# State products of a Mamba-2 tile issued one step earlier, between gate and hs projection, in one PSUM bank

## The chip, the cores and the metric

The kernel runs on one core of one Trainium2 chip. The metric is device time in microseconds; lower is better. The five engines run their own instruction streams and meet at semaphores: TensorE (PE, with its weight loads shown as PEld), VectorE (DVE), ScalarE (ACT), GpSimd (POOL) and SyncE (SP), which issues the transfers. The median of three runs before the change is 1638.9 us (1638.72 to 1639.86).

## The reference, cut to what matters

The program is a layernorm, a Mamba-2 block and a residual, then a layernorm, a linear layer with routed low-rank experts and a residual. Two sequences of 512 tokens, width 512; 128 heads of 64 channels, 8 groups, chunks of 128 tokens. Around the change it is the Mamba-2 scan:

```python
proj = hidden_states @ in_proj_w.T
gate, hBC, dt = jnp.split(proj, [INTER, INTER + CONV_DIM], axis=-1)
hBC = jax.nn.silu(conv4(hBC) + conv_b)                 # hs, Bx, Cx
X = hs * dt[..., None]
Y_diag = jnp.einsum('bclhs,bcshp->bclhp', M, X)         # M = (C.B) * decay within the chunk
decay_states = jnp.exp(A_cs[..., -1:] - A_cs)
states = jnp.einsum('bclhn,bclhp->bchpn', Bc * decay_states, X)
new_states = carry_over_chunks(states, exp(A_last))
Y_off = jnp.einsum('bclhn,bchpn->bclhp', Cc, prev_states) * sdo[..., None]
y = (Y_diag + Y_off) + D * hs
normed = group_rmsnorm(y * silu(gate)) * norm_weight
return normed @ out_proj_w.T
```

Names are shortened here (`conv4` and `carry_over_chunks` stand for the convolution and for the recurrence over chunks).

## The kernel before

Per sequence `b` there is a first part (`bc_steps`: B, C, dt and decay tables), and then 64 tiles of two heads (128 channels by 512 tokens), which run through a software pipeline. `steps` calls `step(tq, tp, ta, tx, tb, tc)` for k from -2 to 64, with the tiles k+4, k+3, k+2, k+1, k, k-1. Each engine has its own `step`, written out by hand, and that order is what the engine executes. Nothing is scheduled by a planner.

What one tile goes through, with the step's name of the tile:

- `tp`: `project_hs` (PE, 12 matmuls in the reduced fp32r format, high and low halves, `bank_a`, line 982).
- `ta`: ScalarE's first tap `u` (L531), three more taps on VectorE (`tap`, L754), silu to `hs` (L591); `project_gate` (PE, 12 fp32r matmuls, `bank_c`, L982) and its silu `sg` (`gate_copy`, L537); the two scans `fall` (`fall_off`, VectorE L806).
- `tx`: four transposes of `hs` (PE, L991, into `bank_c`), ScalarE's scaled copies `x_dec` (6, for the state) and `x_dt` (8, for the diagonal part), both L545; the mask products `m_t` (`mix`, VectorE L811).
- `tb`: the state products B^T x_dec of chunks 0 to 2 (`project_input`, PE L1103), chunk 0 into `bank_c`, chunks 1 and 2 into `bank_b`; ScalarE copies chunk 0 to `state` (L553, semaphore `state_first`), VectorE's `carry` (L796) makes chunks 1 and 2; the diagonal part (`y_diag`, PE L1115, 64-column stationary operands, `bank_d`); the carried state times C (`project_state`, PE L1124, `bank_b`); then y on VectorE (L836, L846, L852, L859) and its fp32r halves.
- `tc`: the output projection (`project_out`, PE L1139 to L1141, 12 fp32r matmuls into `acc`); after each eighth tile the sums of squares (L1149) and the join of the group.

So TensorE's order in a step is: state products(tb), y_diag(tb), transposes(tx), carried state(tb), output projection(tc), gate(ta), hs(tp). The first four are full fp32: a 128x128 matmul is recorded as two rows (a transpose as one). At the last two tiles of a sequence `ta` is gone: then `y_diag` comes ahead of the state products, and the transposes of the next layernorm (`norm_columns`, L991 `xn`) stand among the rest. POOL makes the low halves of the weights (`wlo`, L370, after `hs_pe`), and SyncE issues `fade_row` for a tile after the scans of the tile two before (`fall_done`).

The waits of TensorE that the change touches:

```python
done(pe, "sgate", tb.i + 1)      # in project_input: bank_c was read by gate_copy
done(pe, "state_first", tb.i)    # ahead of the transposes: bank_c's chunk 0 was copied
done(pe, "state_done", ...)      # in project_state: the carry is made
```

## Time and profile before

| what | value |
|---|---|
| median of 3 runs | 1638.9 us |
| the profiled execution, its own time | 1638.6 us |
| its span, first to last instruction | 1636.9 us |
| TensorE busy | 1622.0 us (99%) |
| VectorE, ScalarE, GpSimd busy | 86%, 67%, 42% |
| TensorE's granted clock | full (2.4 GHz) over the span |
| chain that ended last | 93% TensorE, 4% VectorE |
| a step in the middle of a sequence | 11.16 us |

The span is what the profiler saw between first and last instruction; the 1.7 us to the run's own time lie around it. Matmuls are pipelined: a row's duration is longer than the distance to the next row's start, and that distance (the pitch) is what a matmul costs. All working below is done in starts.

### The profile page before, as it was taken

The numbers are of one execution on the slowest core, as the hardware profiler recorded it, in microseconds if no ns is written. First come the engines' busy times: TensorE is split into PE (matmuls) and PEld (weight loads), VectorE is DVE, ScalarE is ACT, GpSimd is POOL, SyncE is SP. The second block draws the span as 40 slices with busy tenths as digits, with TensorE's granted clock in tenths as the row PEclk, the third lists the DMA queues.
The fourth block names the chain that finished last, engine by engine and source line by source line (L and its number), as shares of the span: only waits on it lengthen the run. The fifth ranks groups of instructions, "written<-read, shape, count | busy, mean of one in ns | idle before, by whom it ended". The sixth has DMA issues, their size and how long they took to land.

```text
span 1636.9 us, 29105 instructions
## 1 busy us (share of the span) xinstructions
PE 1622.0 (99%) x9728; PEld 1359.8 (83%) x9728; DVE 1399.8 (86%) x2383; ACT 1095.7 (67%) x2975; POOL 690.1 (42%) x431
## 2 busy tenths in 40 slices
PE   8999999999999999999999999999999999999999
PEld 6888888888888888888788888888888888888876
DVE  6888888889898888888878888889989888898886
ACT  6577666767667676666567767667666666677661
POOL 3254434444444344344334443444534444444340
PEclk9999999999999999999999999999999999999999
DMA  4455444444454444453125544544445444444321
GB/s 143 123 158 139 131 135 143 130 130 147 123 139 142 123 144 121 140 148 117 41 87 170 147 128 134 148 126 142 127 133 137 139 133 142 125 142 136 112 79 52
DMA packets 101556, 210.92 MB, mean 129 GB/s; under 512 B 13600, under 2 KB 30624, under 8 KB 101280
## 3 DMA queue, kind: packets, MB, share of 16 engines
q1 hardware_dynamic: 101408, 209.06, 43.6%
q8 instruction: 79, 1.29, 0.3%
q14 instruction: 69, 0.57, 0.1%
HBM read 205.87 MB, written 3.15 MB: 128 GB/s over the span
## 4 chain that ended last, share of the span: by engine, by line
PE 93%; DVE 4%; issue 1%; ACT 1%; POOL 1%; DMA 0%; SPq 0%; DVEq 0%; POOLq 0%; ACTq 0%
PE bank_a L982 22%; PE bank_c L982 21%; PE bank_d L1115 8%; PE acc L1139 7%; PE acc L1141 7%; PE acc L1140 7%; PE bank_b L1124 5%; PE bank_c L991 4%; PE bank_b L1103 3%; PE acc L982 3%; PE bank_c L1103 2%; PE bank_b L982 1%; PE bank_d L1149 1%; DVE fall L806 1%; PE bank_d L1086 0%
## 5 line engine op out<-in xcount | busy, mean ns | idle before, releaser
L370 POOL TENSOR_TENSOR wlo<-wraw,whi 128x1024 fp32r<-128x1024 f32 x128 | 306.7, 2396 | 767.0 <-PE bank_a L982 742.7
L806 DVE TENSOR_TENSOR_SCAN fall<-fade_row,ident 128x512 f32<-128x512 f32 x256 | 313.1, 1224 | 1.0 <-POOL m_t L343 1.0
L754 DVE SCALAR_TENSOR_TENSOR u<-bank_a,par,u 128x511 f32<-128x511 f32 (+2 forms) x384 | 285.1, 743 | 5.6 <-ACT u L531 5.4
L796 DVE SCALAR_TENSOR_TENSOR state<-state,chunk_decay,bank_b 128x64 f32<-128x64 f32 x512 | 120.9, 278 | 167.0 <-PE bank_b L1103 162.4
L545 ACT ACTIVATE x_dt<-bank_c,dt_tok 128x64 f32<-128x64 f32 x992 | 221.6, 380 | 0.0
L545 ACT ACTIVATE x_dec<-bank_c,decay 128x64 f32<-128x64 f32 x744 | 166.3, 323 | 71.5 <-PE bank_c L991 71.5
L982 PE MATMUL bank_a<-xhi,whi 128*128 128x512 f32 x544 | 213.4, 392 | 0.4 <-DVE u L754 0.4
L1139 PE MATMUL acc<-wo_split,y_split 128*128 128x512 f32 x512 | 212.0, 414 | 0.0
L982 PE MATMUL bank_a<-xhi,wlo 128*128 128x512 f32 x544 | 211.8, 389 | 0.0
L982 PE MATMUL bank_a<-xlo,whi 128*128 128x512 f32 x544 | 211.7, 389 | 0.0
L982 PE MATMUL bank_c<-xhi,whi 128*128 128x512 f32 x512 | 202.2, 395 | 0.0
L1141 PE MATMUL acc<-wo_split,y_split 128*128 128x512 f32 x512 | 200.9, 392 | 0.0
L982 PE MATMUL bank_c<-xlo,whi 128*128 128x512 f32 x512 | 199.9, 391 | 0.0
L1140 PE MATMUL acc<-wo_split,y_split 128*128 128x512 f32 x512 | 199.7, 390 | 0.0
L982 PE MATMUL bank_c<-xhi,wlo 128*128 128x512 f32 x512 | 199.6, 390 | 0.0
L397 POOL TENSOR_TENSOR wo_split<-woraw,wo_split 128x512 fp32r<-128x512 f32 x128 | 166.6, 1302 | 12.2 <-ACT wo_split L562 12.2
L537 ACT ACTIVATE sg<-bank_c 128x512 f32<-128x512 f32 x128 | 76.6, 598 | 135.0 <-PE bank_c L982 131.4
L811 DVE TENSOR_TENSOR m_t<-fall,g_res 128x512 f32<-128x512 f32 x248 | 159.4, 684 | 0.0
L390 POOL TENSOR_TENSOR sqacc<-sqacc,sq 128x512 f32<-128x512 f32 x112 | 147.9, 1320 | 26.9 <-ACT sq L605 26.9
L553 ACT ACTIVATE state<-bank_c 128x128 f32<-128x128 f32 x128 | 35.5, 277 | 174.5 <-PE bank_c L1103 174.5
L1115 PE MATMUL bank_d<-m_t,x_dt 128*64 128x128 f32 x2048 | 140.1, 279 | 1.1 <-DVE m_t L811 1.1
L525 ACT ACTIVATE whi<-wraw 128x1024 fp32r<-128x1024 f32 x128 | 134.9, 1054 | 0.0
(242 smaller groups left out, 3245.3 us busy)
## 6 DMA issues: line engine op xcount, KB each, us to landing
wraw<-in_wmain_dram SPq DMA_DIRECT2D x128, 512.0 KB, 4.3
fade_row<-fade_scratch SPq DMA_DIRECT2D x256, 256.0 KB, 4.3
woraw<-in_wo_dram SPq DMA_DIRECT2D x128, 256.0 KB, 3.2
sdo<-exp_acs_scratch SPq DMA_DIRECT2D x256, 96.0 KB, 4.2
wraw<-in_wbc_dram SPq DMA_DIRECT2D x16, 512.0 KB, 3.5
out_dram<-xacc SPq DMA_DIRECT2D x8, 256.0 KB, 2.0
xacc<-in_x_dram SPq DMA_DIRECT2D x4, 256.0 KB, 3.4
xacc<-in_x_dram SPq DMA_DIRECT2D x1, 1024.0 KB, 7.6
```

The lines of the kernel that those rows point to most:

```text
L370: v.tensor_tensor(wlo[:, tp.q].rearrange("p a k c -> p (a k c)"), wraw[:, tp.q, :], whi[:, tp.q].rearrange("p a k c -> p (a k c)").bitcast ...
L390: v.tensor_tensor(sqacc[:], sqacc[:], sq[:], ALU.add).then_inc(s["sq_acc"], 1)
L397: v.tensor_tensor(wo_split[:, tb.q, 1], woraw[:, tb.q, :], wo_split[:, tb.q, 0].bitcast(F32), ALU.subtract).then_inc(s["wo_lo"], 1)
L545: last = v.activation(out[:, c, ch], bank[:, c * P + i * HD:c * P + (i + 1) * HD], ACT.Copy, scale=head_column(table, tile, c, i))
L754: v.scalar_tensor_tensor(out=u[:, lag:T], in0=bank_a[:, 0:T - lag], scalar=hp[:, TAP3 - lag:TAP3 - lag + 1], in1=u[:, lag:T], op0=ALU.mult ...
L806: v.tensor_tensor_scan(fall[:, i], fade_row[:, ta.q, i], ident4[:], 0.0, ALU.mult, ALU.add)\
L811: v.tensor_tensor(m_t[:, ta.q, i], chunks(fall[:, i]), g_res[:, ta.g], ALU.mult)\
L982: last = v.matmul(out, a(k), c(k), start=start and k == 0 and j == 0, stop=stop and k == KC - 1 and j == 2)
L1115: last = v.matmul(bank_d[i * HD:(i + 1) * HD, c * P:(c + 1) * P], x_dt[:, c, i * HD:(i + 1) * HD], m_t[:, tb.q, i, c, :], start=True, stop ...
L1139: v.matmul(acc[t][:], yhi[:, tok], wohi, start=tc.g == 0, stop=False)
L1140: v.matmul(acc[t][:], yhi[:, tok], wolo, start=False, stop=False)
L1141: last = v.matmul(acc[t][:], ylo[:, tok], wohi, start=False, stop=tc.g == NG - 1)
```

## The change

`project_input` no longer stands in the step of `tb` but one step earlier, for `tx`, after `project_gate(ta)` and ahead of `project_hs(tp)`; for the last tile after the output projection. All three chunks go to `bank_b`, and one semaphore count (`state_pe`) tells of all. ScalarE's copy of chunk 0 moves to the place after `gate_copy` and ahead of `round_weights`. VectorE's `carry` moves between `y_split`'s low half and the second scan. The waits for `state_first` ahead of the transposes and the gate projection, and for `sgate` in `project_input`, fall away.

```diff
@@ ScalarE, step
-                    if tb:
-
-                        done(act, "state_pe", tb.i, 2, 1)
-                        v.activation(state[:, 0, :], bank_c[:, 0:P], ACT.Copy).then_inc(s["state_first"], 1)
                     if ta and ta.n >= 1:
...
                     if ta and not (tb and tb.n == 0):
                         gate_copy(ta)
+                    if tx:
+
+                        done(act, "state_pe", tx.i)
+                        v.activation(state[:, 0, :], bank_b[:, 0:P], ACT.Copy).then_inc(s["state_first"], 1)
@@ VectorE, carry and step
-                        done(dve, "state_pe", tb.i, 2)
+                        done(dve, "state_pe", tb.i)
...
-                    if tb:
-                        carry(tb, 1)
-                        carry(tb, 2)
-                        if not tx:
-                            x_low(b + 1, 1)
+                    if tb and not tx:
+                        x_low(b + 1, 1)
...
+                    if tx:
+                        carry(tx, 1)
+                        carry(tx, 2)
                     if conv:
                         fall_off(ta, 1)
@@ TensorE, project_input and step
-                def project_input(tb):
-                    done(pe, "x_dec_done", tb.i)
-                    done(pe, "x_dt_done", tb.i)
-                    if tb.n:
-                        done(pe, "y_off", tb.i - 1)
-                    if tb.n < NTILE - 1:
-                        done(pe, "sgate", tb.i + 1)
+                def project_input(tx):
+
+                    done(pe, "x_dec_done", tx.i)
+                    if tx.n:
+                        done(pe, "y_off", tx.i - 1)
                     for c in range(NS):
-                        last = v.matmul((bank_b if c else bank_c)[:, c * P:(c + 1) * P], b_res[:, tb.g, c, :],
+                        last = v.matmul(bank_b[:, c * P:(c + 1) * P], b_res[:, tx.g, c, :],
                                         x_dec[:, c, :], start=True, stop=True)
-                        if c in (0, NS - 1):
-                            last.then_inc(s["state_pe"], 1)
+                    last.then_inc(s["state_pe"], 1)
...
-                        if ta:
-                            project_input(tb)
-                            y_diag(tb)
-                        else:
-                            y_diag(tb)
-                            project_input(tb)
+                        y_diag(tb)
...
-                            done(pe, "state_first", tb.i)
                         transposes(hs[:, tx.q, :], tr_bank(tx)).then_inc(s["tr_pe"], 1)
...
+                    if tx and not ta:
+                        project_input(tx)
                     if tx and not ta and tb:
...
                             done(pe, "sgate", tx.i)
-                            if tb:
-                                done(pe, "state_first", tb.i)
                         project_gate(ta)
+                        project_input(tx)
```

On TensorE, in the middle of a sequence (a step that ends a group), the order before runs from the end of the hs projection (`bank_a`) into the state products, the diagonal part, the transposes and the carried state:

```order
L982 MATMUL bank_a<-xlo,whi 128x512
L982 MATMUL bank_a<-xhi,wlo 128x512
L1103 MATMUL bank_c<-x_dec,b_res 128x128
L1103 MATMUL bank_b<-x_dec,b_res 128x128 x2
L1115 MATMUL bank_d<-m_t,x_dt 64x128 x8
L991 MATMUL bank_c<-ident,hs 128x128 x4
L1124 MATMUL bank_b<-c_res,state 128x128 x3
L1139 MATMUL acc<-wo_split,y_split 128x512
```

The same engine with the change: between gate (`bank_c`) and hs projection (`bank_a`):

```order
L982 MATMUL bank_c<-xlo,whi 128x512
L982 MATMUL bank_c<-xhi,wlo 128x512
L1101 MATMUL bank_b<-x_dec,b_res 128x128 x3
L982 MATMUL bank_a<-xhi,whi 128x512
L982 MATMUL bank_a<-xlo,whi 128x512
```

and at the end of the hs projection:

```order
L982 MATMUL bank_a<-xhi,wlo 128x512
L1112 MATMUL bank_d<-m_t,x_dt 64x128 x8
L991 MATMUL bank_c<-ident,hs 128x128 x4
L1121 MATMUL bank_b<-c_res,state 128x128 x3
L1136 MATMUL acc<-wo_split,y_split 128x512
```

The full-fp32 rows stood in one piece between two fp32r pieces; now they stand in two pieces, each between fp32r ones.

ScalarE before, from the gate's silu (L537) to the scaled copies of the next step:

```order
L537 ACTIVATE sg<-bank_c 128x512
L525 ACTIVATE whi<-wraw 128x1024
L553 ACTIVATE state<-bank_c 128x128
L531 ACTIVATE u<-bank_a,par 128x512
L562 ACTIVATE wo_split<-woraw 128x512
L545 ACTIVATE x_dec<-bank_c,decay 128x64 x6
```

ScalarE with the change:

```order
L537 ACTIVATE sg<-bank_c 128x512
L610 ACTIVATE state<-bank_b 128x128
L525 ACTIVATE whi<-wraw 128x1024
L531 ACTIVATE u<-bank_a,par 128x512
L558 ACTIVATE wo_split<-woraw 128x512
L545 ACTIVATE x_dec<-bank_c,decay 128x64 x6
```

The state's copy went past the rounding of the next weights (`whi`) and no longer stands between hs projection and first tap `u`.

VectorE before, end of one step and start of the next:

```order
L884 SCALAR_TENSOR_TENSOR y_split<-yg,par,y_split 128x512
L806 SCALAR_TENSOR_TENSOR fall<-fade_row,ident 128x512
L796 SCALAR_TENSOR_TENSOR state<-state,chunk_decay,bank_b 128x64 x4
L754 SCALAR_TENSOR_TENSOR u<-bank_a,par,u 128x511
L836 SCALAR_TENSOR_TENSOR y<-hs,par,bank_d 128x512
```

VectorE with the change:

```order
L881 SCALAR_TENSOR_TENSOR y_split<-yg,par,y_split 128x512
L796 SCALAR_TENSOR_TENSOR state<-state,chunk_decay,bank_b 128x64 x4
L806 SCALAR_TENSOR_TENSOR fall<-fade_row,ident 128x512
L754 SCALAR_TENSOR_TENSOR u<-bank_a,par,u 128x511
L833 SCALAR_TENSOR_TENSOR y<-hs,par,bank_d 128x512
```

The four carry instructions and the second scan changed places; the carry now belongs to the next tile.

## Rows read from the trace of the kernel before

**Rows 1.** The page: busy time, share of the span, instructions of TensorE.

```profile
PE 1622.0 (99%) x9728; PEld 1359.8 (83%) x9728; DVE 1399.8 (86%) x2383; ACT 1095.7 (67%) x2975; POOL 690.1 (42%) x431
```

**Rows 2.** Timeline, PE, one step: start us, length us, engine, line, what, count.

```profile
404.43 0.83 PE L1124 MATMUL bank_b<-c_res,state 128*128 128x128 f32 x6
...
407.86 0.40 PE L982 MATMUL bank_c<-xhi,whi 128*128 128x512 f32 x1
...
410.59 0.39 PE L982 MATMUL bank_a<-xhi,whi 128*128 128x512 f32 x1
...
413.08 0.39 PE L982 MATMUL bank_a<-xhi,wlo 128*128 128x512 f32 x1
413.31 0.38 PE L1103 MATMUL bank_c<-x_dec,b_res 128*128 128x128 f32 x2
413.53 0.61 PE L1103 MATMUL bank_b<-x_dec,b_res 128*128 128x128 f32 x4
414.07 1.09 PE L1115 MATMUL bank_d<-m_t,x_dt 128*64 128x128 f32 x16
```

**Rows 3.** Timeline, PE, first part of each sequence: fp32 block, then fp32r.

```profile
56.37 1.06 PE L1086 MATMUL acc<-c_res,hs 128*128 128x128 f32 x8
...
60.03 0.39 PE L982 MATMUL bank_b<-xhi,whi 128*128 128x512 f32 x1
...
866.56 1.06 PE L1086 MATMUL acc<-c_res,hs 128*128 128x128 f32 x8
...
870.19 0.39 PE L982 MATMUL bank_a<-xhi,whi 128*128 128x512 f32 x1
```

**Rows 4.** Timeline, PE, last two tiles; [idle before, and who ended it].

```profile
782.59 0.39 PE L982 MATMUL bank_c<-xhi,wlo 128*128 128x512 f32 x1
782.90 1.09 PE L1115 MATMUL bank_d<-m_t,x_dt 128*64 128x128 f32 x16
...
786.60 0.94 PE L1124 MATMUL bank_b<-c_res,state 128*128 128x128 f32 x6 [0.66 <-DVE state L796]
...
792.10 1.09 PE L1115 MATMUL bank_d<-m_t,x_dt 128*64 128x128 f32 x16 [0.54 <-DVE m_t L811]
...
795.20 0.94 PE L1124 MATMUL bank_b<-c_res,state 128*128 128x128 f32 x6 [0.57 <-DVE state L796]
...
801.49 1.19 PE L1011 MATMUL bank_b<-xlo,wdt_hi 128*128 128x512 f32 x4 [0.33 <-DVE xlo L681]
```

**Rows 5.** Timeline, PE, first three tiles of the first sequence.

```profile
84.80 0.39 PE L982 MATMUL bank_c<-xhi,wlo 128*128 128x512 f32 x1
85.36 0.50 PE L982 MATMUL bank_a<-xhi,whi 128*128 128x512 f32 x1 [0.17 <-DVE u L754]
...
98.97 0.63 PE L991 MATMUL bank_c<-ident,hs 128*128 128x128 f32 x4 [0.31 <-ACT state L553]
100.03 0.94 PE L1124 MATMUL bank_b<-c_res,state 128*128 128x128 f32 x6 [0.44 <-DVE state L796]
...
103.55 0.39 PE L982 MATMUL bank_c<-xhi,whi 128*128 128x512 f32 x1
```

**Rows 6.** Timeline, ACT, the scaled copies of the third tile.

```profile
101.08 1.80 ACT L545 ACTIVATE x_dt<-bank_c,dt_tok 128x64 f32<-128x64 f32 x8
```

**Rows 7.** Timeline, ACT, the same step as rows 2, and the one after.

```profile
415.79 1.34 ACT L545 ACTIVATE x_dec<-bank_c,decay 128x64 f32<-128x64 f32 x6 [0.60 <-PE bank_c L991]
416.98 1.78 ACT L545 ACTIVATE x_dt<-bank_c,dt_tok 128x64 f32<-128x64 f32 x8
...
424.89 0.28 ACT L553 ACTIVATE state<-bank_c 128x128 f32<-128x128 f32 x1 [1.39 <-PE bank_c L1103]
```

**Rows 8.** Timeline, PEld, the weight load at the start of the gate projection.

```profile
418.82 0.19 PEld L982 LDWEIGHTS bank_c<-xhi,whi 128*128 128x128 f32 x1
```

**Rows 9.** Timeline, DVE, end of that step and start of the next.

```profile
422.47 1.22 DVE L806 TENSOR_TENSOR_SCAN fall<-fade_row,ident 128x512 f32<-128x512 f32 x1
425.40 0.98 DVE L796 SCALAR_TENSOR_TENSOR state<-state,chunk_decay,bank_b 128x64 f32<-128x64 f32 x4 [1.72 <-PE bank_b L1103]
```

More of the change, by code:

```diff
@@ L1220, in step @@
                             done(pe, "sgate", tx.i)
-                            if tb:
-                                done(pe, "state_first", tb.i)
                         project_gate(ta)
+                        project_input(tx)
                     if tp:
```

1 line of the change is left out of this document (added).

## The prediction, made before the changed kernel was timed

> **What bounds the kernel now.** I read four views, in this order. The page first: TensorE is busy for 1622.0 of 1636.9 us [rows 1], and VectorE, the next, for 86%. So only two things can move the time: what TensorE itself has to do, and the few stretches in which it stands still. Then TensorE's timeline over one step in the middle of a sequence [rows 2]. Pitches, from start to start, tell what a matmul costs: the 12 fp32r matmuls of the hs projection take 413.31 - 410.59 = 2.72 us (0.227 each), and the step, 11.16 us, is one dense row of such blocks, with no idle time of PE's own on any of its lines. The reader is to see that the waits which the change takes away (`state_first` ahead of the transposes, `state_done` ahead of the carried state) cost nothing here: those semaphores come while TensorE is still in the diagonal part. Third, the timelines at the two ends of a sequence [rows 4, 5], where the pipeline fills and drains: there the rows do carry idle time, and its releasers are just the operations that the change moves (ACT state L553, DVE state L796). Last, ScalarE, weight loads and VectorE in the same step [rows 7 to 9], for what could become late.
>
> **Part 1, the same matmuls in another place.** The three state products cost the same in either place but for their borders. Removed from between hs projection and diagonal part: the first product starts 0.23 after the last hs matmul (413.08 to 413.31), so entering full fp32 from fp32r costs nothing; two product rows are 0.22 apart from the next two (413.31 to 413.53), so six are 0.67; and from 413.53 to 414.07, four rows (0.45) and 0.09 more until the half-width diagonal part starts [rows 2]. That 0.09 could be thought to leave with the products. It doesn't: in the last tiles the diagonal part already comes straight behind an fp32r matmul, and starts 782.90 - 782.59 = 0.31 after it, where 0.23 is the pitch [rows 4]. The same 0.09 (0.08 by the rounded starts), so nothing is won or lost at that border.
>
> What the change adds is one more return from full fp32 to fp32r in every step (products, then hs projection). Such a return exists once a step now, from the carried state to the output projection: 404.43 to 407.86 is 3.43 us for six fp32 rows (0.67) and 12 fp32r matmuls (2.72), so 0.04 too much [rows 2]. The bounds are from the first part of each sequence, where 8 rows (0.90) are followed by 12 matmuls (2.72): 60.03 - 56.37 = 3.66, 0.04 to 0.05 too much, and 870.19 - 866.56 = 3.63, only 0.01 to 0.02 too much [rows 3]. I take 0.04, since the pair in rows 2 has the same number of rows ahead of it (six) as the new one. The new return occurs in the steps of `tb` = 2 to 60 and about one more, 60 per sequence (the steps ahead of those are in part 2): 120 x 0.041 = **+4.9 us**, with bounds 120 x 0.015 = 1.8 and 120 x 0.05 = 6.0.
>
> **Part 2, start of a sequence.** Before, the third tile's hs projection waits for VectorE's taps: 84.80 to 85.36 is 0.56 where 0.23 is the pitch, and the first products will lie in that gap of 0.33 and partly cover it. In the next but one step the transposes wait 0.31 for ScalarE's state copy and the carried state 0.44 for the carry [rows 5]. All three go, about 1 us with the restarts. But then the gate projection is next: it overwrites `bank_c`, and has to wait for ScalarE's `x_dt` of the same tile, which ends at 101.08 + 1.80 = 102.88 [rows 6]. ScalarE is busy without a pause up to there, since the gate's silu and y's halves of the first tile come late, and the change only shuffles its work. So the gate starts at about 102.95 in place of 103.55 [rows 5]: **-0.6 us** per sequence, -1.2 in all; bounds 0 and the 1 us.
>
> **Part 3, end of a sequence.** At the last but one tile the carried state idles 0.66 for the carry, at the last one 0.57 [rows 4]. With the products and the carry a step earlier both go: 1.2 us. What is late next is VectorE: `m_t` ahead of the last diagonal part (0.54 now) and `xlo` ahead of the next dt projection (0.33 now) [rows 4]. VectorE is itself in front of a shorter chain there, since the carry of 0.98 [rows 9] no longer waits for products in its midst, so I let these two stay as they are and count **-1.2 us** per sequence, -2.5 in all. Bounds: 0, if they grow by what the others lose, and 2 x 2.1 = 4.2 if all four idle times go (0.66 + 0.57 + 0.54 + 0.33).
>
> **Part 4, what moves beside TensorE.** ScalarE's copy (0.28) goes into a pause of 1.39 [rows 7]: the state copy used to wait that long. Its first tap `u` then starts when the hs projection ends, about 0.1 to 0.2 later against the diagonal part than now at the latest, in front of an idle 0.60 ahead of `x_dec` [rows 7]: hidden. VectorE's carry can't start before the products and the copy are through. Counted from the gate block of this step, they end some 0.67 + 0.2 + 0.3 after 421.75 (the hs projection's start at 410.59 [rows 2], plus a step of 11.16), so near 422.9; the carry then takes 0.9, the second scan 1.2 (that is now at 422.47), done near 425.1, and the next first tap is ready near 426. That spends about 0.9 of the 1.72 idle [rows 9] and is hidden; in steps with layernorm work on top the reserve is some 0.5 smaller. Behind the second scan, SyncE's `fade_row` transfers wait for `fall_done`: they go out 0.9 later, and are read a whole step later. Behind them in the same queue stand `sdo` and the next weights, each with a step's time or several us in hand. POOL's `wlo` waits for `hs_pe`, which comes 0.6 later against the diagonal part; POOL is idle half of the step. All at nothing; if VectorE's cover were gone, each further us would come on the step.
>
> **The sum**, against the profiled execution's own 1638.6: +4.9 - 1.2 - 2.5 = +1.2, so 1639.8. The median of the runs is 0.3 above that execution: **1640.1 us**.
>
> **Rivals.** *A, the return is free.* The run of weight loads may be far enough ahead after only six fp32 rows, and the hs projection may keep its pitch. Then only the ends count: 1638.9 - 3.7 = 1635.2, and down to 1633.5 with part 3 at its best. For it speaks 866.56 to 870.19 [rows 3], nearly free; against it the 3.43 of rows 2, in over 100 steps alike. The Trainium skill (TensorE: Matmul & The Clock Gate, section "Architectural detail: the array is 16x 32x32, not 1x 128x128") says that TensorE's queue is a partial reorder window of 64 that can pull weight loads ahead of matmuls in flight; by that rule alone the loads of the hs projection would be in place before the products end, and this rival would be the result. The trace shows this border as not free in rows 2.
>
> *B, ScalarE becomes the bound (slower).* The gate projection's first weight load starts at 418.82, and `x_dt` ended at 416.98 + 1.78 = 418.76 [rows 7, 8]; by the pitch it would start one matmul ahead of the gate's first, which is at 407.86 + 11.16 = 419.02, so at 418.79. So ScalarE's chain from the transposes to `x_dt` is already as late as it may be, in every step but those that end a group (some 106 steps). The change puts more work between hs projection and transposes out of step with it: the first tap and the rounding of `wo` must fit between the end of the hs projection and the transposes, where 0.60 is idle now and about 0.3 to 0.4 will be. If they slip by more than that, every 0.05 us costs 5.3 us: 1638.9 + 1.2 + 5.3 = 1645.4. Against it: 0.3 us is much for work that now runs at constant lengths.
>
> *C, the ends give little (slower).* The drain's waits are handed to `m_t` and `xlo`: part 3 gives 0, the start 0.6 in all, and the return costs 0.041 or somewhat more: 1638.9 + 4.9 - 0.6 = 1643.2.
>
> *D, nothing happens in the middle and the return is cheap*, 0.02: -1.3 in all, 1637.6, inside the same band as the forecast.
>
> **How the numbers follow.** A measurement of this kernel can tell about 0.2%, 3.3 us, from no change: 1635.6 to 1642.2. Forecast with its neighbours on both sides (and D): 0.58, nearly all of it within the band, its own range 1637.5 to 1642.0. A: 0.16, faster. B: 0.10 and C: 0.16, slower. Some of the forecast's upper side (0.05 an entry, 6.0 in all, with less from the ends) lies at 1642 to 1643. So faster 0.16, same 0.57, slower 0.27. The range 1635.0 to 1644.2 holds the forecast, C and most of A, and leaves out B and the tail of A.
>
> **What would show it.** In the changed profile: a middle step of 11.20 where 11.16 stood, with the hs block some 0.04 above 2.72 from the last product row's pitch on; the diagonal part 0.31 to 0.32 behind the last hs matmul; no idle of TensorE before L991 and L1121 at either end of a sequence; the gate of the fourth tile straight behind ScalarE's `x_dt`; `m_t` and `xlo` still the releasers at the end. A step of 11.16 or less would prove A, a gate load late by more than 0.03 behind its predecessor B, new idle time in front of the last diagonal part and dt projection C. The prediction is wrong if the six-row block costs another amount than 0.04 to return from.

## The result, and the profile after

The changed kernel takes **1646.7 us** (median of 6 runs, 1645.5 to 1647.7), the kernel before 1639.9 (6 runs): a ratio of 1.0041, 95% interval 1.0031 to 1.0052. It is slower by 0.4%, and lies outside the range of the prediction. The profiled execution of it took 1645.98, with a span of 1644.3 against 1636.9.

The page, busy time of the engines of the kernel after (before: [rows 1]):

```profile
PE 1627.5 (99%) x9728; PEld 1340.7 (82%) x9728; DVE 1483.2 (90%) x2383; ACT 1107.4 (67%) x2975; POOL 702.0 (43%) x431
```

Two numbers are to be seen. TensorE has 5.5 us more for the same 9728 matmuls. And VectorE has 83 us more for the same 2383 instructions. Nearly all of that is in one group; here it stands in the view by line (busy time, mean ns of one, idle time before), with that of the scans:

```profile
L806 DVE TENSOR_TENSOR_SCAN fall<-fade_row,ident 128x512 f32<-128x512 f32 x256 | 318.0, 1243 | 1.0 <-POOL m_t L343 1.0
...
L849 DVE TENSOR_TENSOR y<-y 128x384 f32<-128x384 f32 x128 | 155.9, 1218 | 0.1
```

Before, the same addition (`y_sum`, then line 852) had 80.6 us and a mean of 629 ns:

```profile
L852 DVE TENSOR_TENSOR y<-y 128x384 f32<-128x384 f32 x128 | 80.6, 629 | 0.1
```

Where did 7.4 us of span come from? I cut both spans at the first matmul of a diagonal part, the one block that opens every step. "Start" runs from the first diagonal part of a sequence to the third, "middle" from there to that of tile 61 (59 steps), "end" from there to the next sequence or the end of the program.

| part of the span, us | before | after | change | forecast |
|---|---|---|---|---|
| ahead of the first diagonal part | 88.97 | 88.88 | -0.10 | 0 |
| two starts | 20.78 + 20.79 | 21.67 + 21.69 | +1.79 | -1.2 |
| two middles | 665.38 + 665.56 | 669.04 + 669.07 | +7.17 | +4.9 |
| two ends | 104.95 + 70.45 | 104.39 + 69.52 | -1.49 | -2.5 |

**Middle.** TensorE's timeline of one step after, which answers to [rows 2]:

```profile
410.28 0.40 PE L982 MATMUL bank_c<-xhi,whi 128*128 128x512 f32 x1
...
413.01 0.83 PE L1101 MATMUL bank_b<-x_dec,b_res 128*128 128x128 f32 x6
413.60 0.48 PE L982 MATMUL bank_a<-xhi,whi 128*128 128x512 f32 x1
413.91 0.40 PE L982 MATMUL bank_a<-xlo,whi 128*128 128x512 f32 x1
414.15 0.40 PE L982 MATMUL bank_a<-xhi,wlo 128*128 128x512 f32 x1
414.38 0.40 PE L982 MATMUL bank_a<-xhi,whi 128*128 128x512 f32 x1
414.62 0.39 PE L982 MATMUL bank_a<-xlo,whi 128*128 128x512 f32 x1
...
416.23 0.39 PE L982 MATMUL bank_a<-xhi,wlo 128*128 128x512 f32 x1
416.54 1.09 PE L1112 MATMUL bank_d<-m_t,x_dt 128*64 128x128 f32 x16
```

The six products and the hs block take 416.54 - 413.01 = 3.53, where before it was 414.07 - 410.59 = 3.48 [rows 2]. The diagonal part starts 0.31 behind the last hs matmul, as forecast. But the matmuls behind the products follow each other at 0.23 to 0.24 (413.91, 414.15, 414.38, 414.62), nearly all of them, and not at 0.227; it takes some ten until the pitch is back. The block lengths, from the first matmul of a block to the first of the next, are medians over the 106 steps of full length that end no group. Each row is a median of its own, so the rows add up to the step only within 0.01.

| block, us | before | after |
|---|---|---|
| diagonal part, transposes, carried state | 2.108 | 2.107 |
| output projection | 2.842 | 2.854 |
| gate | 2.732 | 2.742 |
| hs and products, both orders | 3.480 | 3.530 |
| step | 11.166 | 11.227 |

**Start.** VectorE, and below it GpSimd, at the first step of the first sequence after:

```profile
88.29 0.95 DVE L796 SCALAR_TENSOR_TENSOR state<-state,chunk_decay,bank_b 128x64 f32<-128x64 f32 x4
89.16 3.33 DVE L806 TENSOR_TENSOR_SCAN fall<-fade_row,ident 128x512 f32<-128x512 f32 x1
92.41 0.72 DVE L754 SCALAR_TENSOR_TENSOR u<-bank_a,par,u 128x511 f32<-128x511 f32 x1
```

```profile
89.03 2.38 POOL L370 TENSOR_TENSOR wlo<-wraw,whi 128x1024 fp32r<-128x1024 f32 x1 [1.74 <-PE bank_a L982]
91.36 2.22 POOL L343 TENSOR_TENSOR m_t<-fall,g_res 128x512 f32<-128x512 f32 x1
```

A scan takes 1.22 [rows 9]. This one takes 3.33: the carry was put ahead of it, so it began 0.13 after GpSimd's subtraction `wlo`, and ended only 1.08 after that one had. The chain that ended last has it as one piece of its own (start, length), between two blocks of TensorE:

```profile
89.24 3.25 DVE fall L806
```

TensorE pays for it at the next products, which wait for `y_off`, and at the fourth tile's gate, which is at 104.16 and not at the forecast 102.95:

```profile
95.06 0.91 PE L1101 MATMUL bank_b<-x_dec,b_res 128*128 128x128 f32 x6 [1.06 <-DVE y L843]
...
104.16 0.50 PE L982 MATMUL bank_c<-xhi,whi 128*128 128x512 f32 x1 [0.29 <-ACT x_dt L545]
```

**End.** The last two tiles of the first sequence, TensorE, then VectorE and GpSimd (TensorE before: [rows 4], and the row that stands first here):

```profile
790.90 0.66 PE L991 MATMUL bank_a<-ident,xn 128*128 128x128 f32 x4 [0.61 <-DVE xlo L681]
```

```profile
789.99 0.83 PE L1121 MATMUL bank_b<-c_res,state 128*128 128x128 f32 x6
...
796.15 0.65 PE L991 MATMUL bank_a<-ident,xn 128*128 128x128 f32 x4 [1.89 <-DVE xlo L681]
797.35 1.09 PE L1112 MATMUL bank_d<-m_t,x_dt 128*64 128x128 f32 x16 [0.55 <-DVE m_t L811]
...
799.94 0.94 PE L1121 MATMUL bank_b<-c_res,state 128*128 128x128 f32 x6 [0.90 <-DVE state L796]
```

```profile
792.07 2.70 DVE L849 TENSOR_TENSOR y<-y 128x384 f32<-128x384 f32 x1
...
795.41 0.68 DVE L681 TENSOR_TENSOR xlo<-bank_a,xhi 128x512 fp32r<-128x512 f32 x1
...
797.22 1.78 DVE L881 SCALAR_TENSOR_TENSOR y_split<-yg,par,y_split 128x512 fp32r<-128x512 f32 x1
798.91 0.97 DVE L796 SCALAR_TENSOR_TENSOR state<-state,chunk_decay,bank_b 128x64 f32<-128x64 f32 x4
```

```profile
791.98 2.37 POOL L354 TENSOR_TENSOR wlo<-wraw,whi 128x1024 fp32r<-128x1024 f32 x1
796.85 1.59 POOL L390 TENSOR_TENSOR sqacc<-sqacc,sq 128x512 f32<-128x512 f32 x1 [2.49 <-ACT sq L601]
```

The first carried state (789.99) has no wait any more. But `xlo` now keeps TensorE 1.89 (0.61 before, on the same transposes), since the `y_sum` ahead of it on VectorE takes 2.70 under GpSimd's subtraction for the next sequence. And at the last tile the wait for the carry did not go but grew, from 0.57 to 0.90 (in the second sequence from 0.56 to 0.90): on VectorE the carry stands straight behind `y_split` (797.22), which takes 1.78 where alone it takes 0.73, since it began 0.37 after GpSimd's `sqacc`. That this lengthening makes the wait is read from these rows; no run takes `sqacc` away.

### The profile page after: what moved, and what is told of

Same layout as the page of the kernel before. It is cut to its first block, busy times and chain, and to the rows that moved or that the text cites. A ratio compares the mean times of both kernels' runs of the same rounds, so it can differ in the third digit from the quotient of the medians.

```text
span 1644.3 us, 28989 instructions
## 1 busy us (share of the span) xinstructions
PE 1627.5 (99%) x9728; PEld 1340.7 (82%) x9728; DVE 1483.2 (90%) x2383; ACT 1107.4 (67%) x2975; POOL 702.0 (43%) x431
## 3 DMA queue, kind: packets, MB, share of 16 engines
HBM read 205.87 MB, written 3.15 MB: 127 GB/s over the span
## 4 chain that ended last, share of the span: by engine, by line
PE 92%; DVE 4%; issue 2%; ACT 1%; POOL 0%; DMA 0%; SPq 0%; DVEq 0%; POOLq 0%; ACTq 0%
PE bank_a L982 22%; PE bank_c L982 20%; PE bank_d L1112 7%; PE acc L1138 7%; PE acc L1136 7%; PE acc L1137 7%; PE bank_b L1121 5%; PE bank_b L1101 5%; PE bank_c L991 4%; PE acc L982 3%; PE bank_b L982 1%; PE bank_d L1146 1%; DVE fall L806 1%; DVE y L849 0%; PE acc L1086 0%
## 5 line engine op out<-in xcount | busy, mean ns | idle before, releaser
L370 POOL TENSOR_TENSOR wlo<-wraw,whi 128x1024 fp32r<-128x1024 f32 x128 | 313.0, 2445 | 772.2 <-PE bank_a L982 746.3
L754 DVE SCALAR_TENSOR_TENSOR u<-bank_a,par,u 128x511 f32<-128x511 f32 (+2 forms) x384 | 285.3, 743 | 90.9 <-ACT u L531 90.5
L806 DVE TENSOR_TENSOR_SCAN fall<-fade_row,ident 128x512 f32<-128x512 f32 x256 | 318.0, 1243 | 1.0 <-POOL m_t L343 1.0
L531 ACT ACTIVATE u<-bank_a,par 128x512 f32<-128x512 f32 x128 | 99.5, 777 | 199.8 <-PE bank_a L982 199.8
L982 PE MATMUL bank_a<-xhi,whi 128*128 128x512 f32 x544 | 226.5, 416 | 0.0
L593 ACT ACTIVATE y_split<-yg,par 128x512 fp32r<-128x512 f32 x128 | 92.8, 725 | 122.8 <-DVE yg L856 122.7
L397 POOL TENSOR_TENSOR wo_split<-woraw,wo_split 128x512 fp32r<-128x512 f32 x128 | 170.5, 1332 | 8.7 <-ACT wo_split L558 8.6
L849 DVE TENSOR_TENSOR y<-y 128x384 f32<-128x384 f32 x128 | 155.9, 1218 | 0.1
L1112 PEld LDWEIGHTS bank_d<-m_t,x_dt 128*64 128x64 f32 x2048 | 109.2, 136 | 45.5 <-issue 43.7
```

Of the source, the lines that this page charges most:

```text
L370: v.tensor_tensor(wlo[:, tp.q].rearrange("p a k c -> p (a k c)"), wraw[:, tp.q, :], whi[:, tp.q].rearrange("p a k c -> p (a k c)").bitcast ...
L397: v.tensor_tensor(wo_split[:, tb.q, 1], woraw[:, tb.q, :], wo_split[:, tb.q, 0].bitcast(F32), ALU.subtract).then_inc(s["wo_lo"], 1)
L754: v.scalar_tensor_tensor(out=u[:, lag:T], in0=bank_a[:, 0:T - lag], scalar=hp[:, TAP3 - lag:TAP3 - lag + 1], in1=u[:, lag:T], op0=ALU.mult ...
L806: v.tensor_tensor_scan(fall[:, i], fade_row[:, ta.q, i], ident4[:], 0.0, ALU.mult, ALU.add)\
L849: v.tensor_tensor(y1[:, P:T], y1[:, P:T], y2[:], ALU.add).then_inc(s["y_sum"], 1)
L982: last = v.matmul(out, a(k), c(k), start=start and k == 0 and j == 0, stop=stop and k == KC - 1 and j == 2)
```

## The experiments

### What a change from short to long rows costs

One extra 128 x 128 fp32 matmul (into `bank_b`) between gate and hs of the kernel before, then three, then six short ones in fp32r; and one extra behind the hs block. Theory R: the return from fp32 to fp32r costs. Theory Q: the loss grows with the number of short rows ahead. These kernels add work to the computation. Each was timed once, beside one run of the kernel before (1639.1); what is read from them are medians over the 106 steps of a profile.

```
+def extra(tb, tp):
+    if tp:
+        done(pe, "y_off", tb.i)
+    for c in range(1):          # 3 in gap_three
+        v.matmul(bank_b[:, 0:P], b_res[:, tb.g, c, :], ident, start=True, stop=True)
...
 project_gate(ta)
+if tb and tp:
+    extra(tb, tp)
```

> The kernel before, with one extra full-fp32 128x128 matmul (two rows, result thrown away, into the free first quarter of bank_b) between gate and hs projection in every middle step; computes the same. Theory R (every return from full fp32 to fp32r costs about 0.05 us, whatever number of rows ran ahead of it): step 11.16 + 0.22 + 0.05 = 11.43 us, the 12 hs matmuls longer than 2.72 by 0.05. Rival Q (the loss builds up with the number of short-pitch rows, because weight loads lose their lead): two rows cost 0.02 at most, step 11.40, hs block 2.73 to 2.74. Both: about 120 steps, so span + 32 (R) or + 29 us (Q).

> The kernel before, with the same extra full-fp32 matmul, but behind the hs projection, directly ahead of the state products, so that the number of returns to fp32r stays as it was; computes the same. Both theories: only its own two rows, step 11.16 + 0.22 = 11.38 to 11.39 us, hs block 2.72. If the step is 11.43 here as well, an extra return is not what costs the 0.05.

> As gap_one with three extra full-fp32 matmuls (six rows) between gate and hs projection: the length of block that the changed kernel has there, while the state products stay in their old place. Computes the same. R and Q: step 11.16 + 0.67 + 0.05 to 0.06 = 11.88 to 11.89 us. If the hs block is longer than 2.72 by 0.05 and the output projection's block is as long as in the kernel before, the loss is all at the new return; if the output projection grows too (it is 0.01 longer in the changed kernel), the loss is carried from block to block.

> The kernel before, with six short fp32r matmuls (128 columns, weights of the hs projection, result thrown away in bank_b) between gate and hs projection; no full fp32 there. Computes the same. R (the format change costs): hs block stays 2.72, step longer by the six alone (0.06 to 0.11 each). Q (short rows use up the lead of the weight loads, in any format): hs block longer by 0.03 to 0.05 as in the changed kernel.

| kernel | middle step | extra rows and hs block | above the rows' own price and hs alone | time |
|---|---|---|---|---|
| gap_one | 11.446 | 0.138 + 2.856 | +0.050 | 1671.4 |
| gap_three | 11.893 | 0.584 + 2.856 | +0.048 | 1725.5 |
| gap_short_r | 11.893 | 0.619 + 2.823 | +0.05 | 1725.7 |
| end_one | 11.394 | 2.722 (hs alone) | 0.000 | 1665.3 |

One fp32 matmul shows as two short rows. A short row costs 0.112 in the middle of a block, in fp32 and in gap_short_r's fp32r alike, and the hs block alone 2.722. TensorE's timeline of gap_one, then of gap_short_r:

```profile
406.55 0.38 PE L1100 MATMUL bank_b<-ident,b_res 128*128 128x128 f32 x2
406.69 0.48 PE L982 MATMUL bank_a<-xhi,whi 128*128 128x512 f32 x1
407.00 0.40 PE L982 MATMUL bank_a<-xlo,whi 128*128 128x512 f32 x1
407.23 0.40 PE L982 MATMUL bank_a<-xhi,wlo 128*128 128x512 f32 x1
407.47 0.40 PE L982 MATMUL bank_a<-xhi,whi 128*128 128x512 f32 x1
```

```profile
406.88 0.79 PE L1100 MATMUL bank_b<-xhi,whi 128*128 128x128 f32 x6
407.50 0.44 PE L982 MATMUL bank_a<-xhi,whi 128*128 128x512 f32 x1
407.78 0.40 PE L982 MATMUL bank_a<-xlo,whi 128*128 128x512 f32 x1
408.02 0.40 PE L982 MATMUL bank_a<-xhi,wlo 128*128 128x512 f32 x1
```

Neither theory holds. Two rows cost the same 0.05 as six, so Q falls; six short rows that never leave fp32r cost it as well, so R falls. What the three have in common is the change of pitch, from rows of 0.11 to rows of 0.227. The weight loads show what comes with it: in the steady hs block of before each load starts 0.223 ahead of its matmul; behind short rows the first starts 0.028 ahead (0.061 in gap_short_r), and of the next nine distances eight are 0.001 to 0.009 longer than 0.227 (medians over all steps). Whether the late first load is the cause or goes along with it, no run here separates. In end_one the extra rows join others just as short, and the two blocks lose nothing but their own 0.223 (the gate block is 0.010 longer, 2.743, as it is in the other three).

Gap_three answers one question more: with the same six rows at the new place its output projection stays at 2.840. So the new return by itself does not lengthen the output projection, which the changed kernel has at 2.854.

### What the one bank costs by itself

The kernel before with all chunks in `bank_b`, one count, and the products still behind hs. The waits for `bank_c` (`sgate` in `project_input`, `state_first`) fall away here too.

```
-last = v.matmul((bank_b if c else bank_c)[:, c * P:(c + 1) * P], b_res[:, tb.g, c, :],
+last = v.matmul(bank_b[:, c * P:(c + 1) * P], b_res[:, tb.g, c, :],
...
-    if c in (0, NS - 1):
-        last.then_inc(s["state_pe"], 1)
+last.then_inc(s["state_pe"], 1)
```

> The kernel before with only the change of bank: all four chunks of the state products in bank_b, one count, ScalarE's copy and VectorE's carry read from there, the products still between the hs block and the diagonal part. Theory P (the loss sits where the products stand, each change from short rows to long rows costs 0.05): no new change of pitch, the middle step stays at 11.166 with products at 0.758, total 1639.1 within 1.0. Rival B (one bank or one count costs something itself, by the 0.011 a step that out and gate grew by in the changed kernel): middle step 11.177, total 1640.4.

1642.1 us (10 runs), ratio 1.0018, 1.0009 to 1.0028: slower by 2.7, and neither expectation was right. The step is 11.180; over both middles that is 1.8, and 0.8 more stands in the end of the first sequence. Two opposite things are in it. The carried state now waits 0.035: ScalarE may read chunk 0 only after all three chunks are written, and VectorE's carry follows later.

```profile
414.85 0.28 ACT L553 ACTIVATE state<-bank_b 128x128 f32<-128x128 f32 x1 [1.84 <-PE bank_b L1101]
```

```profile
415.16 0.98 DVE L796 SCALAR_TENSOR_TENSOR state<-state,chunk_decay,bank_b 128x64 f32<-128x64 f32 x4 [1.34 <-ACT state L553]
```

(415.16 is 0.42 after the start of the diagonal part at 414.74; before it was 425.40 - 425.23 = 0.17 [rows 2, 9].) Against that, output projection and gate are shorter by 0.009 and 0.012. So the second bank of before did its work, and something in those two blocks was already late before.

### Is x_dt late in every step?

ScalarE leaves out the last two of its eight `x_dt` activations, in the kernel before and in the changed one.

```
-by_head(x_dt, dt_tok, tx, NT).then_inc(s["x_dt_done"], 1)
+by_head(x_dt, dt_tok, tx, NT if tx.n < 2 else NT - 1).then_inc(s["x_dt_done"], 1)
```

> The kernel before, with ScalarE leaving the last two of its eight x_dt activations out from the third tile of each sequence on (the last 128 tokens of x_dt stay old; part of the computation is left out), some 0.45 less between the transposes and the gate block. Theory X (already before, the gate block waits some 0.02 a step for x_dt): out and gate together go from 5.574 to 5.553 as in the kernel with only the bank changed, step 11.145, total 1636.3. Rival (x_dt is in time and the two blocks' hundredths come from elsewhere): step 11.166, total 1639.1.

> The changed kernel with the same two x_dt activations left out (part of the computation is left out). Theory X: out and gate go from 5.596 to 5.555 or less, products and hs stay at 3.530: step 11.19 instead of 11.227, total near 1641.5 beside 1646.0; what is left against the shortened kernel before (11.145) is the return's 0.045. Rival: all of the 0.061 comes from the pitch after the products, x_dt has no part: step stays 11.227.

| block, us | before | xdt_short_before | after | xdt_short_after |
|---|---|---|---|---|
| output projection | 2.842 | 2.838 | 2.854 | 2.848 |
| gate | 2.732 | 2.720 | 2.742 | 2.722 |
| step | 11.166 | 11.147 | 11.227 | 11.207 |
| time | 1639.8 | 1636.5 | 1646.7 | 1643.8 |

Theory X holds: the wait for `x_dt` costs 0.02 a step, though TensorE shows no idle time, and it costs the same in both kernels. So it explains none of the difference: 11.207 stands against 11.147, again 0.060. Over both middles of the trace the shorter `x_dt` saves 2.2 us before and 2.4 after; the rest of the difference in time lies outside them. Each of the two was timed once. For the changed kernel I had expected 11.19, too low, because I took its extra 0.02 in these two blocks for `x_dt` as well. What remains is 0.050 at the new return and 0.010 in the output projection.

### The output projection's 0.010, and the carry put back

> The changed kernel with ScalarE's copy and VectorE's carry back at their places of before, at the start of the next step; the state products stay between gate and hs, in one bank. If the out block's 0.010 a step comes from TensorE's new order: out 2.852, step 11.22. If it comes from the new place of the carry (or of what it moved on VectorE and ScalarE): out 2.840, step 11.215 or less. On either account products and hs stay at 3.530; the first step goes back to about 8.6 as the carry no longer stands ahead of the second scan, the last two tiles lose their gain: total 1645 to 1647.

```
+    if tb:
+        carry(tb, 1)
+        carry(tb, 2)
...
-    if tx:
-        carry(tx, 1)
-        carry(tx, 2)
```

(ScalarE's copy goes back too, to the start of the next step.) Output projection 2.852, gate 2.742, step 11.227: the 0.010 comes with TensorE's new order, not with the carry. It is the same in all the kernels: 2.852 to 2.854 in the six with the new order and the whole `x_dt`, 2.839 to 2.842 in those with the old one and two banks. Matmul by matmul its pitches are those of the new hs block but for the first (235 there), 229, 233, 236, 224, 231, 236, 228, 232, 231 ns, where before they were 231, 231, 236, 228, 232, 231 and then 227. Why the same six rows ahead cost 0.010 more to leave in this order stays open.

The time is 1644.6 (5 runs), 2.1 below the changed kernel. The first step is 8.60 again, not 9.78, but the second is 12.66 and not 11.89, as its carried state waits 1.20 for the carry: the starts give 0.4 each. The end of the first sequence is 103.45 and that of the second 69.48, where the changed kernel has 104.39 and 69.52. I had expected both ends to lose their gain. They keep it although the carried states wait 0.80 and 0.90 again: what the ends gain comes from the early products, not from the early carry. (One bank alone gains nothing there: 105.72 in bank_only. The first end is even shorter than the changed kernel's since `y_sum` takes 1.33 in it and not 2.70.)

### The scan under GpSimd

Theory D: a VectorE instruction with two inputs in SBUF, begun while GpSimd's subtraction runs, is held until that ends, and does its own work behind it. The changed kernel with the first tile's carry behind the second scan:

```
-    if tx:
+    if tx and tx.n:
         carry(tx, 1)
         carry(tx, 2)
     if conv:
         fall_off(ta, 1)
+    if tx and not tx.n:
+        carry(tx, 1)
+        carry(tx, 2)
```

> The changed kernel with VectorE's carry of the first tile of each sequence put behind the second scan of the next tile instead of ahead of it; all else as changed. Theory D (the second scan was pushed under GpSimd's wlo subtraction and held there): the scan goes back from 3.33 to about 1.2, the first step from 9.78 to about 8.6 and the next from 11.9 to at most 12.2, 1.0 to 1.2 less in each sequence, total 1643.6 to 1644.0 beside 1646.0. Rival: the first step is set by ScalarE's chain and by the later products, whatever the scan takes: within 0.4 of the changed kernel.

1644.2 (6 runs), 0.2 above the upper end of what was expected; the first step and the scan came out as expected. The two scans together take 3.35, the second about 1.2, and the carry, which reads `bank_b`, lies under `wlo` unharmed:

```profile
86.09 3.35 DVE L806 TENSOR_TENSOR_SCAN fall<-fade_row,ident 128x512 f32<-128x512 f32 x2 [0.51 <-POOL m_t L343]
89.36 0.95 DVE L796 SCALAR_TENSOR_TENSOR state<-state,chunk_decay,bank_b 128x64 f32<-128x64 f32 x4
```

```profile
88.98 2.63 POOL L370 TENSOR_TENSOR wlo<-wraw,whi 128x1024 fp32r<-128x1024 f32 x1 [1.74 <-PE bank_a L985]
```

Steps one and two are 8.61 and 12.17, together 20.77 where before it is 20.78. So the overlap accounts for all of the start's +0.9 a sequence, and the -0.6 that I forecast is not there even without it: the gate of the fourth tile is at 103.20, 14.37 after the first diagonal part, where before it was 103.55 - 88.97 = 14.58; those 0.2 go into the gate's restart behind its wait (2.88 for 2.74) and the new return. Of the forecast's 0.6 the other 0.4 is ScalarE's: the `x_dt` for which that gate waits ends at 103.15, 14.32 behind the first diagonal part, where before it ended 13.91 behind it [rows 6].

```profile
101.35 1.80 ACT L545 ACTIVATE x_dt<-bank_c,dt_tok 128x64 f32<-128x64 f32 x8
```

### The additions under GpSimd

> The changed kernel with one wait more on GpSimd: its subtraction for the next sequence's bc weights, in the last two tiles of the first sequence, begins after VectorE's y_sum addition of that tile. Theory D (the two-input addition under GpSimd's two-input subtraction is held until that ends): y_sum at 792 takes 0.56 instead of 2.70, TensorE's wait for xlo (1.89) goes to under 0.3, the end of the first sequence gains 1.0 to 1.8, total 1644.2 to 1645.0 beside 1646.0. Rival: the addition is short but the wait stays with another input of xlo, or the later subtraction delays the next sequence's first block: within 0.5 of the changed kernel.

```
 if tb and not ta and b + 1 < NB:
+    done(pool, "y_sum", tb.i)
     split_bc(b + 1, tb.n - (NTILE - 2), None)
```

1647.8 (4 runs), 1.1 more than the changed kernel, against the forecast. VectorE, then GpSimd:

```profile
792.04 0.56 DVE L850 TENSOR_TENSOR y<-y 128x384 f32<-128x384 f32 x1
...
793.85 3.93 DVE L812 TENSOR_TENSOR m_t<-fall,g_res 128x512 f32<-128x512 f32 x2
```

```profile
792.68 2.87 POOL L354 TENSOR_TENSOR wlo<-wraw,whi 128x1024 fp32r<-128x1024 f32 x1 [0.68 <-DVE y L850]
```

The mechanism is as theory D has it, the benefit is not: `y_sum` is back to 0.56, and the next two-input instruction, `m_t` (1.28 for two), takes its place with 3.93. TensorE's last diagonal part waits 3.15 for it. Held up in the same way was ends_only (the kernel before in one bank, the last two tiles' products and carry early, and this same wait on GpSimd):

> The kernel before with all chunks in one bank and the products behind the hs block as before, apart from the last two tiles of each sequence: there products, copy and carry come one step early as in the changed kernel, and GpSimd's subtraction for the next sequence waits for y_sum. The theories agree on the middle (11.166 a step) and the start (as before). If the end's gain is as the changed kernel shows it (0.55 and 0.88) and GpSimd's overlap adds 1.0 or more to the first: 1639.1 - 1.4 - 1.0 = 1636.7, between 1636.0 and 1637.8. If the end's gain hung on the early products of the tiles before: 1638.5 to 1639.5.

1643.4 (9 runs): `y_sum` is 0.56 there too, and `m_t` 3.92. 1636.7 had been expected, from a middle of 11.166 where one bank makes it 11.180. It is 1.2 above bank_only, and its step of the last but one tile is 11.20 where bank_only has 9.48. So GpSimd's subtraction has to leave the last two tiles altogether:

```
-if tb and not ta and b + 1 < NB:
-    split_bc(b + 1, tb.n - (NTILE - 2), None)
+if tb and not tx and b + 1 < NB:
+    split_bc(b + 1, 0, None)
...
 v.tensor_tensor(rms[:], ms[:], neg_half[:], ALU.pow).then_inc(s["rms_done"], 1)
+if tc and not tb and b + 1 < NB:
+    split_bc(b + 1, 1, None)
```

> The changed kernel with GpSimd's two subtractions for the next sequence's bc weights moved behind its wo_split of the last tile (the first) and behind its rms (the second), so that they lie under TensorE's and VectorE's work at the border and not under the last two tiles' y_sum and m_t. Theory D (a VectorE operation with two SBUF inputs is held under GpSimd's subtraction): y_sum at 792 and m_t at 794 take 0.56 and 1.28 for two, the wait for xlo goes, steps 62 and 63 of the first sequence lose 1.0 to 2.0 against the changed kernel; total 1644.0 to 1645.0 beside 1646.0. Rival: the subtraction then meets the first block of the second sequence and gives as much back: 1646 or more.

1646.9 (5 runs). Now `y_sum` is 0.56 and the two `m_t` 1.28, and the step of the last but one tile falls from 9.31 to 7.15. But the stretch to the next sequence grows from 86.63 to 88.72, and the rival had it right: the second subtraction meets the first block there. The same row pair in ends_two_banks, and what TensorE waits for behind it:

```profile
806.77 2.51 DVE L728 TENSOR_SCALAR sg<-sqacc 128x512 f32<-128x512 f32 x1
809.20 2.71 DVE L698 SCALAR_TENSOR_TENSOR xacc<-acc,rms,xacc 128x512 f32<-128x512 f32 x4
```

```profile
806.42 2.58 POOL L354 TENSOR_TENSOR wlo<-wraw,whi 128x1024 fp32r<-128x1024 f32 x1
```

```profile
812.06 0.47 PE L992 MATMUL acc<-xhi,whi 128*128 128x512 f32 x1 [1.30 <-DVE xacc L698]
```

`sg<-sqacc` takes 0.43 where GpSimd is idle. It has a single input, but is one of VectorE's fast ones (0.43 for 512 elements, where `tensor_tensor` needs 0.69). It too is held. Ends_two_banks came out at 1638.8, by its rival (1638.5 to 1640) and not at the 1636.7 of the theory.

### With GpSimd out of the way

The second subtraction is put ahead of `rms` and behind `sqacc`. In **mended** this is done to the changed kernel, together with the late first carry. In **ends_two_banks** and **ends_split_mid** it is the kernel before, two banks and all, in which only the tiles 62 and 63 of each sequence have products, copy and carry a step early; the first of them has the second subtraction behind `rms`, the other ahead of it.

```
-if tb:
+if tb and tb.n < NTILE - 2:
     carry(tb, 1)
     carry(tb, 2)
...
+if tx and tx.n >= NTILE - 2:
+    carry(tx, 1)
+    carry(tx, 2)
...
 project_gate(ta)
+if tx.n == NTILE - 2:
+    project_input(tx)
```

> The kernel before, two banks and all, apart from the last two tiles of each sequence, whose products, copy and carry come one step early in one bank, and GpSimd's two subtractions moved as in the run split_last. The theory: middle 11.166, the ends gain the 0.55 and 0.88 that the changed kernel showed and 1.0 or more by GpSimd's move: 1639.1 - 1.4 - 1.0 = 1636.7, between 1635.7 and 1637.8. Rival: the end's own gain is used up by m_t or by the next sequence's first block: 1638.5 to 1640.

> The changed kernel with the first tile's carry behind the second scan, GpSimd's first bc subtraction behind its wo_split of the last tile, and the second behind its sqacc of the last tile and ahead of its rms. Theory D: the starts as in carry_first_late (step 0 at 8.6), the last steps of the first sequence as in split_last (step 62 at 7.15), the border back to 87.0 or less since the second subtraction starts 7 to 8 earlier than in split_last: 1644.2 - 2.1 = 1642.1, between 1641.3 and 1643.2. What then stays against the kernel before is the middle's 0.060 x 120 = 7.2 less the ends' gain of some 3.5. Rival: the overlap moves on to yet another operation: 1644 or more.

> The kernel ends_two_banks with GpSimd's second subtraction ahead of its rms instead of behind it. Middle 11.166 to 11.174, last steps as in ends_two_banks, the border between the sequences back from 89.14 to 87.0 to 88.0: 1638.8 - 1.5 = 1637.3, between 1636.5 and 1638.3, beside 1639.5 for the kernel before. Rival: the second subtraction now holds an operation of the border: 1638.8 or more.

| kernel | middle step | first end | time | ratio to before |
|---|---|---|---|---|
| before | 11.166 | 104.95 | 1639.3 | |
| after | 11.227 | 104.39 | 1646.7 | 1.0041 |
| ends_two_banks | 11.174 | 104.85 | 1638.8 | 0.9994 (0.9984 to 1.0003) |
| mended | 11.227 | 102.25 | 1642.1 | 1.0019 (1.0010 to 1.0028) |
| ends_split_mid | 11.173 | 102.77 | **1636.2** | **0.9982 (0.9973 to 0.9990)** |

Each ratio is to runs of the kernel before made beside that kernel (medians 1639.3 to 1639.9).

VectorE and GpSimd in ends_split_mid at the place where `y_sum` took 2.70 and `sg` 2.51:

```profile
788.50 0.56 DVE L859 TENSOR_TENSOR y<-y 128x384 f32<-128x384 f32 x1
...
806.42 0.43 DVE L728 TENSOR_SCALAR sg<-sqacc 128x512 f32<-128x512 f32 x1
```

```profile
794.36 2.39 POOL L354 TENSOR_TENSOR wlo<-wraw,whi 128x1024 fp32r<-128x1024 f32 x1
...
800.55 2.40 POOL L354 TENSOR_TENSOR wlo<-wraw,whi 128x1024 fp32r<-128x1024 f32 x1
```

Mended gives just the expected 1642.1: with these overlaps gone, the end of the first sequence is worth 2.7, and what stays against the kernel before is the middle. Ends_split_mid takes the good part of the change without that middle, and is faster than the kernel before by 0.18%, with an interval that excludes 1; it is 1.1 better than expected. Its middle step is 11.173 although nothing was changed there, so steps of kernels with the same middle differ by up to about 0.007.

How much of the gain is GpSimd's move alone was not run: before, the `y_sum` of the last but one tile already took 1.35. In the second sequence GpSimd has no such subtraction, and there the early products and carry alone bring the end from 70.45 to 69.55.

## Why the prediction was wrong, by its own steps

**What bounds the kernel.** Right that TensorE's row of matmuls is dense, and that the removed waits cost nothing in the middle. The carry, though, ends at 425.40 + 0.98 = 426.38 [rows 9], under the transposes and not in the diagonal part, 0.37 ahead of the carried state's start at 426.75: closer than the prediction has it, and in bank_only 0.035 too late. The sentence "no idle time" hid 0.02 a step: the wait for `x_dt` [rows 7, 8] costs that in both kernels, as the two runs without its last part show.

**Part 1, the return.** The largest part of the miss in the middle is this term: mechanism in place, size too small, cause named wrongly. The border to the diagonal part kept its 0.09, as said. The return was taken at 0.041, from the pair in [rows 2]; it measured 0.050, and 0.010 came on top in the output projection, whose cause is open. Over both middles that is 7.2 and not 4.9. The upper bound, 0.05 an entry, was just the value of the return itself; the output projection's 0.010 had no term and no bound. And it is no matter of fp32: gap_short_r pays the same.

**Part 2, the start.** Wrong in sign: -1.2 forecast, +1.8 measured. The step that failed is that only TensorE and ScalarE were followed there. The carry, put ahead of a scan, moved that scan under GpSimd's `wlo` (1.22 to 3.33). With it moved back the start is as before, still without the gain, since "the change only shuffles its work" failed too: ScalarE's `x_dt` ended 0.41 later.

**Part 3, the end.** Right in sign, 1.5 of 2.5, but in good part by luck. "With the products and the carry a step earlier both go" failed at one of the two tiles: the wait for the carry went at the last but one and grew at the last, 0.57 to 0.90, in mended as well: there too `y_split` takes 1.77 under GpSimd's `sqacc`, ahead of the carry. And carry_back keeps the gain with both waits in place (0.80 and 0.90). "I let these two stay as they are" held for `m_t` (0.54 and 0.55); the `xlo` ahead of the dt projection went (0.33), and another one, ahead of the transposes, grew from 0.61 to 1.89 in the first sequence, a wait that the sum did not have. Without that overlap the end of the first sequence gives 2.7 by itself.

**Part 4, "all at nothing".** True of the middle: VectorE had some 75 us more in `y_sum` there, and TensorE didn't see it, since VectorE stood idle for 167.0 us ahead of the carry before, and after for 90.9 ahead of `u` and 11.0 ahead of the carry (view by line). Not true of either end of a sequence, where VectorE has no such cover. The list looked at when instructions start, not at what runs beside them.

**Rivals.** A did not happen: the first load of the hs block is 0.028 ahead of its matmul, not several matmuls ahead. The Trainium skill's rule of a queue of 64 that can pull loads ahead (TensorE: Matmul & The Clock Gate, section "Architectural detail: the array is 16x 32x32, not 1x 128x128"), as the prediction used it, gives 1635.2 here, and the rows contradict that use of it: loads go ahead of matmuls, but by one (0.223). B did not happen in the middle, where the gate's load starts 0.05 behind `x_dt` in both kernels. C, "the ends give little", was nearest, and still 3.5 too low, for lack of the start's loss and the return's true size. The forecast's 0.57 for "same" was too much: all three misses had the same sign, and no term of the sum stood for what GpSimd does beside VectorE, which made most of two of them.

The sum as measured: -0.1 ahead, +1.8, +7.2, -1.5, in all +7.4 of span.

## What to carry to other kernels

Price a block of short matmuls put between long ones by its borders as well: here 0.04 to 0.05 us for every change from 128-column to 512-column matmuls, whatever the number of short ones (two or six) and their format. Before an instruction of VectorE is moved, lay GpSimd's timeline beside it: one with two SBUF inputs that begins under a GpSimd subtraction does its work only when that has ended (a scan of 1.22 took 3.33), and a wait that avoids it for one instruction may hand it to the next. A change that pays only where the pipeline drains can be made for the last tiles alone (1636.2 against 1639.3 here).

## What the runs showed of the hardware

I had not expected how strictly VectorE is held. In the changed kernel's trace, these instructions with two SBUF inputs began while GpSimd ran an operation on 512 or more elements a partition; `u`, with one of its inputs in PSUM, stands below them:

```
instruction               begun under GpSimd   longer than alone   median us   alone
y_sum  (y, y)                    110                 107             1.37      0.55
scan   (fade_row, ident)           5                   5          up to 3.33    1.22
yg     (y, sg)                     8                   8             1.67      0.69
y_lo   (yg, y_split)               6                   6             1.71      0.73
u      (bank_a, u)               358                   0             0.74      0.74
```

The three of `y_sum` that were not longer began in GpSimd's last 0.13 us; the others ended 0.41 to 0.42 behind GpSimd's operation. In the kernel before `y_sum` was held as well, but for less (median 0.60, longest 1.65). GpSimd's `pow` on four elements a partition holds nothing: 12 scans and 12 `m_t` began under its `rms` at their usual length. GpSimd's own operations are longer at times too: its `wlo` takes 2.38 in the median and up to 3.28, its `wo_split` 1.30 and up to 2.06.

The Trainium skill states this (SBUF — State Buffer, section "Who interferes with whom"): a VectorE instruction with two SBUF inputs contends with a GpSimd instruction that reads SBUF, and so does one in a two-port mode; the first to issue keeps the pair of ports, and the other waits for its whole length. The traces agree, with 3.33 for 1.22 and 2.70 for 0.56; the 2.51 for 0.43 of `sg` fits the two-port mode, but no row shows which mode it ran in. `u` and the carry, with one operand in PSUM, go untouched at 0.74 and 0.95. The `pow` is where the traces differ from that rule: it reads SBUF, and held none of 24. Laid beside the timelines of VectorE and GpSimd of before, the rule would have pointed to the scan at the start.

The other finding is that a semaphore which comes just in time is not free. TensorE shows no idle time before the gate, whose load starts 0.05 behind `x_dt`; with `x_dt` 0.4 earlier the step is 0.02 shorter, 2.2 us over both middles of the trace (1636.5 in all against the 1639.8 of the kernel before, from one run).
